# A selective scan stage: one scan instruction over three channel blocks for 9 of 16 states, a ring of eight products, and another order of work

**Profile.** One profiled execution on the slowest core, in us unless ns is written; L12 is line 12 of the kernel. 1 busy time (PEld: TensorE's weight loads), 2 busy tenths in 40 slices (PEclk: granted clock), 3 DMA queues, 4 the chain that ended last, 5 costly groups with the idle time before them and its releaser, 6 DMA issues. The chain is left out here.

```text
span 9992.6 us, 127174 instructions
## 1 busy us (share of the span) xinstructions
PE 8306.1 (83%) x37557; PEld 5054.1 (51%) x37557; DVE 7459.1 (75%) x8825; ACT 4684.6 (47%) x9720; POOL 5005.5 (50%) x1965
## 2 busy tenths in 40 slices
PE   7999999996666664888888888888888888889999
PEld 4666666665554552444444444444444444456666
DVE  3555555555999997999999999998999999933333
ACT  1222222224555553555555555555555555534444
POOL 0000000003766664788788787887878878800000
PEclk9999999998888886999999999999989999989999
DMA  5656666563232322222222222222222222234444
GB/s 138 156 143 151 151 146 156 142 151 71 63 82 68 77 77 72 69 72 77 70 70 77 69 73 74 72 76 68 73 76 71 71 75 71 71 108 124 125 119 116
DMA packets 333310, 952.60 MB, mean 95 GB/s; under 512 B 69200, under 2 KB 201200, under 8 KB 310896
## 3 DMA queue, kind: packets, MB, share of 16 engines
q1 hardware_dynamic: 310576, 789.77, 30.9%
q0 software_dynamic: 11264, 77.21, 3.3%
q10 hardware_dynamic: 10752, 77.10, 2.3%
HBM read 778.67 MB, written 165.21 MB: 94 GB/s over the span
## 5 line engine op out<-in xcount | busy, mean ns | idle before, releaser
L1643 POOL TENSOR_TENSOR l_hc<-l_h,l_crep 128x1176 f32<-128x1176 f32 x1024 | 2737.7, 2681 | 896.9 <-DVE l_h L1682 443.3
L433 PE MATMUL l_psum_conv<-l_hi,l_toep 112*128 112x432 f16 (+8 forms) x9600 | 2587.3, 332 | 10.5 <-issue 8.2
L1470 PE MATMUL l_psum_y<-l_hc,l_ident 128*128 128x392 f32 x6168 | 2232.5, 504 | 121.6 <-DVE l_y L1688 119.3
L1682 DVE TENSOR_TENSOR_SCAN l_h<-l_decay,l_state,l_psum_dub 128x392 f32<-128x392 f32 x2016 | 1930.1, 1013 | 22.0
L1470 PEld LDWEIGHTS l_psum_y<-l_hc,l_ident 128*128 128x128 f32 x6168 | 1207.9, 198 | 1040.8 <-issue 274.5
L433 PE MATMUL l_psum_conv<-l_lo,l_toep 112*128 112x416 f16 (+5 forms) x4800 | 1591.6, 332 | 0.0
L912 POOL TENSOR_TENSOR l_acc<-l_acc,l_prod 96x1568 f32<-96x1568 f32 x224 | 1014.3, 4530 | 535.7 <-ACT l_prod L1028 520.2
L1555 ACT ACTIVATE l_decay<-l_delta,l_aneg 128x392 f32<-128x392 f32 x2313 | 1261.4, 610 | 3.2 <-POOL l_delta L1599 2.5
L433 PEld LDWEIGHTS l_psum_conv<-l_hi,l_toep 112*128 112x128 f16 x9600 | 947.6, 99 | 612.8 <-issue 17.4
L1665 DVE TENSOR_TENSOR l_psum_dub<-l_du,l_psum_b 128x1176 f32<-128x1176 f32 x768 | 1064.5, 1386 | 75.8 <-POOL l_du L1604 36.8
L389 POOL DMA_DIRECT2D l_x<-in_x x32 | 16.5, 516 | 1984.4 <-DVEq L648 1929.8
(11 more groups left out here) (227 smaller groups left out, 12468.1 us busy)
## 6 DMA issues: line engine op xcount, KB each, us to landing
l_toep<-taps_l SPq DMA_DIRECT2D x384, 645.8 KB
l_crep<-bc_seq SPq DMA_DIRECT2D x1028, 196.0 KB, 3.4
l_toep<-taps_l SPq DMA_DIRECT2D x384, 173.2 KB
l_brep<-bc_seq SPq DMA_DIRECT2D x514, 98.0 KB, 3.2
l_x<-x SPq DMA_DIRECT2D x132, 294.0 KB, 4.7
x<-l_xo SPq DMA_DIRECT2D x130, 294.0 KB, 3.5
l_x<-in_x POOLq DMA_DIRECT2D x32, 1176.0 KB, 8.4
x<-l_out ACTq DMA_DIRECT2D x32, 1176.0 KB, 8.7
```

The costliest lines, as they stand in the source:

```text
L433: last = mm(CV[j][:, i0 * B:(i0 + n) * B], rows_[:, r * PITCH:r * PITCH + OUT], img[:, p, i0 + d:i0 + d + n, c * B:(c + 1) * B], start=(d ...
L1470: last = mm(Yb[k][:, 0:TS], ident[:], hc[:, n % RING, k, :], start=(n == 0), stop=(n == NST - 1))
L1643: nc.gpsimd.tensor_tensor(hc[:, n % RING], h[:, n % 4], crep[:, q % CRING, n % CN, :].unsqueeze(1).to_broadcast([128, ND, TS]), ALU.mult). ...
L1682: v.tensor_tensor_scan(h[:, n % 4, k, :], decay[:, nth(n) % 4, k, :], Db[:, k, 0:TS], start, ALU.mult, ALU.add).then_inc(h_done, 1)
```

**Timings so far.**

- time, median of 3 runs: 9983.24 us (9973.81 to 9985.04)
- the profiled execution's own time: 9994.31 us
- its span in the trace: 9992.6 us
- TensorE (PE) busy: 8306.1 us, 83%
- VectorE (DVE) busy: 7459.1 us, 75%
- ScalarE (ACT) busy: 4684.6 us, 47%
- GpSimd (POOL) busy: 5005.5 us, 50%
- first and last scan start: 3998.3 us, 8741.0 us
- mean granted TensorE clock: 0.923 of full

**Reference program.**

```python
def step(h, inp):                       # A = -exp(A_log), 192 channels x 16 states
    d_t, x_t, b_t, c_t = inp
    h = jnp.exp(d_t[..., None] * A) * h + (d_t * x_t)[..., None] * b_t[:, None, :]
    y_t = jnp.einsum('bdn,bn->bd', h, c_t)
    return (h, y_t)
...
proj = seq @ W_proj.T + b_proj          # seq: group-normed x as tokens
x_in, delta, Bm, Cm = ...               # 192, 192, 16 and 16 columns of proj
delta = jax.nn.softplus(delta + dt_bias)
y = _selective_scan(x_in, delta, A, Bm, Cm, D)   # + x_in * D
out = y @ W_out.T + b_out
...
x = x + L0_conv(gn(x)); x = x + L1_conv(gn(x)); x = x + L2_conv(gn(x)); x = x + L3_conv(gn(x))
```

**Patch.** For nine of the twelve states that VectorE drives (all but 6, 10 and 14) the three block scans become one scan over 3 x 393 elements. The first column of each block is extra: the decay there is 0, and the driven value is the state kept from the step before, so that the scan restarts in each block. ScalarE copies the kept state (or zero, in the first step) into column 0 of `du` ahead of each drive (`first_column`), and column 0 of `bcs` holds 1 or 0 so that the spread row is 1 there; `psum_dub` is written as one contiguous row across its banks for these states. Besides that:

- the ring of products `hc` has 8 places instead of 4, and `u` 2 instead of 4;
- projections and output projections are issued at states 0, 1, 2, 4, 7, 8, 9 and 11, 12, 14 (before 1, 2, 3, 5, 6, 7, 9 and 11, 13, 15);
- ScalarE's `keep` of a group is at the state after its issue, behind the copy of the state just scanned, and no longer at the state ahead of it;
- VectorE finishes y at state 4 instead of 3, takes the residuals at states 12, 13 and 15 instead of 11, 13 and 15, and takes the statistics of a step at state 3 of a later turn instead of at a turn's end;
- at state 4 TensorE spreads the next row ahead of the projection;
- `normalise` comes at state 13 for the step after next, `middle_part` at 9, and GpSimd's small pieces one or two states later.

```diff
--- before.py
+++ after.py
@@ -1190,10 +1190,11 @@
 NST = 16
 TS = 392
 STEPS = PX // TS
+TE = TS + 1
 BROWS = 2 * NST
 PARTS3 = 4 * BROWS
 BACKLOG = 4
-RING = 4
+RING = 8
 CN = 2
 CRING = 4
 CGROUPS = NST // CN
@@ -1233,18 +1234,19 @@
         gn = sb("gn", [128, ND, 2])
         xc = sb("x", [128, 4, ND, TS])
         xn = sb("xn", [128, ND, TS])
-        u = sb("u", [128, 4, ND, TS])
+        u = sb("u", [128, 2, ND, TS])
         e = sb("e", [128, ND, TS])
         delta = sb("delta", [128, 2, ND, TS])
-        du = sb("du", [128, 2, ND, TS])
+        du = sb("du", [128, 2, ND, TE])
         bval = sb("b", [PARTS3, TS])
         rest = sb("rest", [PARTS3, TS])
-        bcs = sb("bcs", [PARTS3, 2, TS], BF16)
+        bcs = sb("bcs", [PARTS3, 2, TE], BF16)
         crep = sb("crep", [128, CRING, CN, TS])
         brep = sb("brep", [128, 2, TS])
         dubp = sb("dub_pool", [128, ND, TS])
-        decay = sb("decay", [128, 4, ND, TS])
-        h = sb("h", [128, 4, ND, TS])
+        decay = sb("decay", [128, 4, ND, TE])
+        h = sb("h", [128, 4, ND, TE])
+        zero = sb("zero", [128, ND])
         state = sb("state", [128, NST, ND])
         hc = sb("hc", [128, RING, ND, TS])
         ys = sb("y", [128, ND, TS])
@@ -1252,7 +1254,9 @@
         o6 = sb("o_bn", [128, ND, STEPS, 6])
         omx = sb("o_max", [128, ND, STEPS])
         stat = sb("stat", [128, ND, 3])
-        Db = ctx.enter_context(nc.psum_tensor("l2_psum_dub", [128, ND, 512], F32))
+        dub = ctx.enter_context(nc.psum_tensor("l2_psum_dub", [128, ND * 512], F32))
+        row = dub[:, 0:ND * TE]
+        Db = dub[:].rearrange("p (k x) -> p k x", k=ND)
         Yb = [bank(f"psum_y{k}") for k in range(ND)]
         Bb = bank("psum_b")
         Pb = bank("psum_p")
@@ -1266,10 +1270,11 @@
         bc_out, c_in, b_in = sem("bc_stored"), [sem(f"c{k}_loaded") for k in range(CRING)], [sem(f"b{k}_loaded") for k in range(2)]
         b_done = sem("b_spread")
         decay_done, decayp_done, dub_done, dubp_done = sem("decay"), sem("decay_psum"), sem("du_b"), sem("du_b_pool")
+        first_set = sem("first_column")
         h_done, hc_done = sem("scanned"), sem("h_c")
         state_kept, y_done = sem("state_kept"), sem("state_summed")
         ys_done, out_done, stored = sem("y_plus_du"), sem("out"), sem("stored")
...
@@ -1291,7 +1296,9 @@
         BGROUP, UGROUP = ND, ND + 1
         PREP = 2 * ND + 1
         TURN = STEPS * (PREP + ND)
-        ISSUE = (1, 2, 3, 5, 6, 7, 9, 11, 13, 15)
+        ISSUE = (0, 1, 2, 4, 7, 8, 9, 11, 12, 14)
+        RESIDUAL = (12, 13, 15)
         def pooled(n):
@@ -1300,6 +1307,10 @@
         def nth(n):
             return n // ODD * (ODD - 1) + n % ODD
+        def fused(n):
+            return not pooled(n) and n not in (6, 10, 14)
         def state_of(m):
             return m // (ODD - 1) * ODD + m % (ODD - 1)
...
@@ -1460,7 +1471,7 @@
                 if n == 0:
                     pe.wait_ge(split, at(i, j, 3, 3))
                 pe.wait_ge(dub_done, at(i, j, NV, nth(n) + 1))
-                mm(Bb[:, 0:TS], sel[:, n, :], bcs[:, j % 2, :], start=True, stop=True).then_inc(b_done, 1)
+                mm(Bb[:, 0:TE], sel[:, n, :], bcs[:, j % 2, :], start=True, stop=True).then_inc(b_done, 1)
             def add_state(i, j, n):
                 pe.wait_ge(hc_done, at(i, j, NST, n + RING + 1))
@@ -1471,7 +1482,8 @@
                 last.then_inc(y_done, 1)
...
@@ -1481,6 +1493,8 @@
             with pe.Fori(0, PAIRS) as i:
                 for j in range(STEPS):
                     for n in range(NST):
+                        if n == BACKLOG:
+                            spread(i, j, n + 1)
                         if n in ISSUE:
                             group = ISSUE.index(n)
                             for ci in range(ND):
@@ -1489,7 +1503,7 @@
                                 else:
                                     project_out(i, j - 1, group - PREP, ci)
                         add_state(i, *divmod(j * NST + n - BACKLOG, NST))
-                        if not pooled(n):
+                        if not pooled(n) and n != BACKLOG:
                             spread(i, *divmod(j * NST + n + 1 + pooled(n + 1), NST))
             for n in range(NST - BACKLOG, NST):
                 add_state(PAIRS, -1, n)
@@ -1520,11 +1534,11 @@
                     if not isinstance(i, int):
                         act.wait_ge(bc_out, at(i, j, 16))
                         act.wait_ge(split, at(i, j, 3))
-                    a_(bcs[:, j % 2, :], Pb[0:PARTS3, 0:TS], ACT.Identity, bias=b_bc[:, 0:1])
+                    a_(bcs[:, j % 2, 1:TE], Pb[0:PARTS3, 0:TS], ACT.Identity, bias=b_bc[:, 0:1])
                     a_(bval[:], Pb[0:PARTS3, 0:TS], ACT.Identity, bias=b_bc[:, 0:1]).then_inc(p_kept, 1)
                 else:
                     k = n - UGROUP
-                    a_(u[:, j % 4, k, :], Pb[:, 0:TS], ACT.Identity, bias=vec[:, k, 0:1]).then_inc(p_kept, 1)
+                    a_(u[:, j % 2, k, :], Pb[:, 0:TS], ACT.Identity, bias=vec[:, k, 0:1]).then_inc(p_kept, 1)
             def softplus(i, j):
@@ -1536,59 +1550,77 @@
             def middle_part(i, j):
                 act.wait_ge(split, at(i, j, 3, 1))
-                a_(bcs[SPLIT, j % 2, :], rest[SPLIT], ACT.Copy).then_inc(split, 1)
+                a_(bcs[SPLIT, j % 2, 1:TE], rest[SPLIT], ACT.Copy).then_inc(split, 1)
             def keep_state(i, j, n):
-                act.wait_ge(h_done, at(i, j, NST * ND, n * ND + 5 * ND))
-                a_(state[:, n, :], h[:, n % 4, :, TS - 1], ACT.Copy).then_inc(state_kept, 1)
-            def decays(i, j, n):
+                act.wait_ge(h_done, at(i, j, NST * ND, (n + 5) * ND))
+                a_(state[:, n, :], h[:, n % 4, :, TE - 1], ACT.Copy).then_inc(state_kept, 1)
+            def first_column(i, j, n):
+                act.wait_ge(dub_done, at(i, j, NV, nth(n) + 1))
+                if j % STEPS == 0:
+                    a_(du[:, j % 2, :, 0], zero[:], ACT.Copy).then_inc(first_set, 1)
+                else:
+                    act.wait_ge(state_kept, i * (STEPS * NST - 1) + ((j - 1) * NST + n + 1))
+                    a_(du[:, j % 2, :, 0], state[:, n, :], ACT.Copy).then_inc(first_set, 1)
+            def decays(i, j, n, k):
                 m = nth(n)
-                if n == 0:
+                if n == 0 and k == 0:
                     act.wait_ge(delta_du, at(i, j, 2, 1))
-                if not isinstance(i, int):
+                if k == 0 and not isinstance(i, int):
                     before, turn = state_of((m - 4) % NV), (m - 4) // NV
-                    act.wait_ge(h_done, at(i, j + turn, NST * ND, before * ND + 5 * ND))
-                for k in range(ND):
-                    a_(decay[:, m % 4, k, :], delta[:, j % 2, k, :], ACT.Exp, scale=aneg[:, k, n:n + 1]).then_inc(decay_done, 1)
+                    act.wait_ge(h_done, at(i, j + turn, NST * ND, (before + 5) * ND))
+                a_(decay[:, m % 4, k, 1:TE], delta[:, j % 2, k, :], ACT.Exp, scale=aneg[:, k, n:n + 1]).then_inc(decay_done, 1)
             def decay_psum(i, j, n, k):
-                act.wait_ge(h_done, at(i, j, NST * ND, (n - 1) * ND + k + 1 + 4 * ND))
+                act.wait_ge(h_done, at(i, j, NST * ND, (n + 4) * ND if fused(n - 1) else (n + 3) * ND + k + 1))
                 a_(Db[:, k, 0:TS], delta[:, j % 2, k, :], ACT.Exp, scale=aneg[:, k, n:n + 1]).then_inc(decayp_done, 1)
...
             with act.Fori(0, PAIRS) as i:
                 for j in range(STEPS):
                     for n in range(NST):
+                        if pooled(n):
+                            decay_psum(i, j, n, 1)
                         if n > 0 or j > 0:
                             keep_state(i, *divmod(j * NST + n - 1, NST))
+                        if pooled(n):
+                            decay_psum(i, j, n, 2)
+                        if n - 1 in ISSUE[:PREP]:
+                            keep(i, j + 1, ISSUE.index(n - 1))
                         if not pooled(n + 3):
-                            decays(i, *divmod(j * NST + n + 3, NST))
-                        if n == 0:
-                            normalise(i, j + 1)
+                            decays(i, *divmod(j * NST + n + 3, NST), 0)
+                        if not pooled(n + 3):
+                            decays(i, *divmod(j * NST + n + 3, NST), 1)
+                        if not pooled(n + 1):
+                            first_column(i, *divmod(j * NST + n + 1, NST))
+                        if not pooled(n + 3):
+                            decays(i, *divmod(j * NST + n + 3, NST), 2)
                         if n == 4:
                             softplus(i, j + 1)
-                        if n == 8:
+                        if n == 9:
                             middle_part(i, j + 1)
+                        if n == 13:
+                            normalise(i, j + 2)
                         if pooled(n + 1):
                             decay_psum(i, j, n + 1, 0)
```

(95 more changed lines are left out.)

**Estimate beforehand.** VectorE was taken to bound the scan stage, released by TensorE. Terms of -2.6 - 5.2 + 10.4 = +2.6 us per turn, times 64, gave +166 us; with somewhat taken off, 10100 us, range 9860 to 10230.

**Effect.** New time over old: 1.0108, so slower.

The changed kernel takes 10090.62 us (10084.93 to 10093.18) where the kernel before took 9983.67 us (9973.81 to 9985.04) on the same chip: a ratio of 1.0108, 95% interval 1.0091 to 1.0126. It is slower by about 1%.

The account below looks back on a forecast made before the run.

Parts of the forecast that it names:

- What bounds the stage: Scan stage: VectorE bounds it and TensorE releases it; a turn is 74.1 us, with 5.2 us waiting for TensorE.
- What goes away: Per turn of the scan stage: 2.6 us of VectorE work through nine fused states, and 5.2 us of waits for TensorE.
- both old waits: VectorE's waits for TensorE before y (189.3 us) and the residuals (91.3 us) over 54 turns: 5.2 us per turn, removed.
- What is added: New VectorE waits for the spread product before states 2, 9, 10 and 13: 6.2 us per turn, 10.4 with lower clock.
- The sum: Scan stage: -2.6 - 5.2 + 10.4 = +2.6 us per turn, times 64 = +166 us, somewhat reduced for smaller stalls.
- The other side: TensorE's clock stays high after idling: waits 6.2 us, turn 1.6 us shorter, 9880 us; faster was given 0.36.

**Why the kernel became slower, and where the prediction was right and wrong.**

**Main cause.** The change is slower because its new order puts TensorE's spread product, which VectorE needs for the next state, behind a projection that has to wait: twice per turn for ScalarE, which reads the projection bank out only after the scan just running, and once for VectorE's first residual. TensorE stands idle for 3.6, 1.9 and 3.1 us in these places, often comes back at the lower clock (the wait behind was longer than at the high clock in 44, 29 and 27 of 48 turns), and VectorE then waits. In the trace after, VectorE waits for the spread product for 576.4 us; all its waits for TensorE in this stage before were 360.3 us. With only ScalarE's read-outs moved ahead of the copy of the state, the kernel took 0.9778 of the time before instead of 1.0108; with the spread product issued first at states 1, 8 and 12 it took 0.9695.

**What bounds the stage.** Said: of VectorE's turn of 74.1 us, 5.2 us are waiting for TensorE and the rest, 68.9, is work. Measured over 48 turns: a turn of 74.16 us with 5.43 us of waits. Right.

**What goes away.** Said: both old waits, 5.2 us per turn. Right: of 345 us before y and the residuals 9.2 us is left. That the later places of y and the residuals did this, and not the longer ring or another part of the new order, was not isolated. Said too: two instructions less are worth 0.29 us, 2.6 us per turn. The mechanism holds, but the term was too large. From the start of a product to that of the next it was 4.33 us before, with three scans (5001.19 to 5005.52 us in the trace), and is 4.14 us with one. The timeline after, a fused state and one in three pieces:

```profile
6067.14 1.39 DVE L1698 TENSOR_TENSOR l_psum_dub<-l_du,l_psum_b 128x1179 f32<-128x1179 f32 x1
6068.63 2.61 DVE L1714 TENSOR_TENSOR_SCAN l_h<-l_decay,l_psum_dub 128x1179 f32<-128x1179 f32 x1
6071.28 1.39 DVE L1698 TENSOR_TENSOR l_psum_dub<-l_du,l_psum_b 128x1179 f32<-128x1179 f32 x1
6072.70 2.87 DVE L1719 TENSOR_TENSOR_SCAN l_h<-l_decay,l_state,l_psum_dub 128x392 f32<-128x392 f32 x3
```

The single scan takes 2.61 us instead of 2.87, 0.26 us less, but it starts 1.49 us after its product's start where the first of three starts after 1.42. With every scan in three pieces again a turn held 68.23 us of work instead of 66.47: 0.20 us for a fused state, 1.76 us for nine. Two thirds of the forecast. Against the kernel before, a turn's work fell from 74.16 - 5.43 = 68.73 us to 66.47 us; the other 0.5 us is there with every scan in three pieces too. From start to start, with the waits left out, the scans of the twelve driven states then take 34.01 us per turn and the twelve products 16.74, before 34.34 and 16.93; why was not isolated.

The two kinds of scan also show what the fixed part is: 1179 elements take 2609 ns and 392 elements with start value 0 take 948 ns (medians), so, as an estimate, 2.11 ns for an element and about 120 ns for the instruction. The product of 1176 elements and the residual of 392 (1386 and 620 ns) give, as an estimate across two operations, 0.98 ns for an element. The Trainium skill, "DVE: opcode table, instruction layouts, handler registers and perf-mode slots", section 6 (Datapath and trigger behaviour), says that the built-in scan runs at half throughput; the trace agrees. That is why merging scans can win only their fixed part.

**What is added.** Said: at the high clock waits of 2.0 us before state 2, 1.5 before state 9, 0.6 before state 10 and 2.1 before state 13. In the turns with the high clock, and throughout the run with useless matmuls in the idle time, the traces show 1.67, 1.14, none and 2.05 us. (The forecast's own terms for state 2, 1.25 us for the read-out, 4.6 for TensorE and 4.0 for VectorE, give 1.85 us and not 2.0.) The places and the order of events were right, the one before state 10 did not come, a small one before state 6 (0.32 us) was not seen, and the others were up to 0.4 us too large. Projection, sum and spread take 4.4 us together and not 4.6, since groups of six matmuls follow on each other every 1.98 us, though each one's own time reads 2.14; and product and fused scan, which TensorE has to beat, take 4.14 us and not 4.0. That is also why no wait came before state 10: from one spread to the next TensorE needs 4.12 us there (6084.87 to 6088.99 us in the trace after), and VectorE 4.14.

Said: the lower clock adds 2.4 us before state 2 and 1.8 before state 13, and for state 9 it had no such term: 10.4 us in all. Measured: mostly 1.7 us where it strikes, before each of the three. The forecast took its 2.4 us from a place in the kernel before where a projection took 4.15 us and the sum behind it 2.85, each in place of 2.14 (that is 2.7 us, and not 2.4); in the changed kernel, at 6045.80 us, the projection took 3.93 us and the sum behind it 2.14 again. Before state 2 the wait is 3.36 us in nearly every turn (mean 3.26), before state 9 it is 2.83 or 1.14 us (mean 2.16), before state 13 it is 2.05, 3.74 or up to 4.97 us (mean 3.29). The sum is 9.15 us, so this term was 1.2 us too large as a whole, and wrongly shared out: the order alone makes 4.86 us before the three states (said: 5.6, and 0.6 before state 10), and the lower clock adds 1.59, 1.02 and 1.24 us in the mean, 3.85 in all (said: 2.4, 0 and 1.8).

**The sum.** Forecast -2.6 - 5.2 + 10.4 = +2.6 us per turn. Measured -2.26 (work) - 5.43 (old waits) + 9.15 (new waits) = +1.46 us, times 64 = +93 us, close to the 94.2 us between the two spans. The sum itself came to 10149 us, 59 us above the measured 10090.62 us: the new waits had been put 1.2 us per turn too high, of which a gain in work put 0.3 too high gave back only a part. The forecast of 10100 us lay so near because 49 us were taken off by judgement, for stalls that were not named; that closeness is luck.

**The other side.** Said: if the clock stays high, 9880 us. With 19 useless matmuls per turn in the idle time ahead of these three places, and nothing else changed, the clock was high behind all three in every one of 48 turns (granted clock over the stage 0.95, against 0.91 in the changed kernel), the waits were 1.67, 1.14 and 2.05 us, and the kernel took 0.9849 of the time before, 9841 us. So the clock decided the direction. The forecast of a loss was right only because the idle time of 3.6, 1.9 and 3.1 us did bring the lower clock often enough, and among these places was one, state 9, for which the forecast had no such term. The Trainium skill, "TensorE: Matmul & The Clock Gate", section "Why this matters for your kernels", warns of idle gaps between bursts of matmuls for this reason; the trace agrees for state 1, where 3.93 us followed on 3.61 us of idle time. The length of the gap did not settle it, though: the lower clock also followed on 1.93 us, and the high one on 3.14 us.

**What to carry to other kernels.**

When engines work through fixed lists, price a move in one engine's list by what stands behind it in the others': read-outs a few instructions later cost 4.8 us of 75.6 here, because the one matmul that the busiest engine needed stood behind the one that needed the bank. Put a short operation that releases the bottleneck ahead of a long one that may wait. And when TensorE idles ahead of work on the critical path, reckon that work at both clocks: the difference can outweigh the whole gain of a change.

**What the runs showed of the hardware that was not expected.**

The length of the idle time just before does not tell the clock behind it. In the changed kernel the six matmuls at state 12, behind 2.75 to 3.14 us of idle time, took 2.24 us in 21 of 48 turns and 4.29 us in 12, the latter all behind 3.13 or 3.14 us. After the same 3.14 us they took 2.24 us in one turn of that kernel (granted clock 1.00 of full) and 3.72 us in one turn of the kernel with the read-outs moved ahead (0.58):

```profile
6023.78 2.24 PE L1465 MATMUL l_psum_p<-l_y,l_wo 128*128 128x392 f32 x6 [3.14 <-DVE l_xo L1731]
```

```profile
6035.17 3.72 PE L1465 MATMUL l_psum_p<-l_y,l_wo 128*128 128x392 f32 x6 [3.14 <-DVE l_xo L1731]
```

After 3.63 us the clock was high (1.00) in the kernel with the spread product issued first at states 1, 8 and 12, and after 1.93 us it was low for most of the time (0.63) in the changed kernel:

```profile
6080.43 0.34 PE L1474 MATMUL l_psum_b<-l_bcs,l_sel 128*128 128x393 bf16 x1 [3.63 <-DVE l_psum_dub L1698]
6080.61 2.14 PE L1447 MATMUL l_psum_p<-l_xn,l_wdt 128*128 128x392 f32 x6
```

```profile
6079.12 3.45 PE L1451 MATMUL l_psum_p<-l_xn,l_wu 128*128 128x392 f32 x6 [1.93 <-ACT l_u L1541]
```

GpSimd's product of `h` and C became faster, 2475 ns in the mean after and 2681 before, with the same count of elements. It is as fast with all scans in three pieces, so the fused scan is not the reason; among what else differs is the place of its operands (rows of 393 elements, read from the second on). The cause was not isolated:

```profile
L1675 POOL TENSOR_TENSOR l_hc<-l_h,l_crep 128x1176 f32<-128x1176 f32 x1024 | 2533.9, 2475 | 1249.2 <-DVE l_h L1714 697.3
```
